# Attention with routing: the order of GpSimd's bias, gathers and dispatches in a batch

### What is the reference?

```python
x = x + 0.5 * _L0_ffn_ref(_layernorm(x), gate_w, w1, w2)    # 16 experts, top 2, capacity 1280
x = x + _L0_attn_ref(_layernorm(x), W_qkv, b_qkv)           # causal, one head of 256
x = x + 0.5 * _L0_ffn_ref(_layernorm(x), gate_w, w1, w2)
# _L0_ffn_ref: sigmoid(xf @ gate_w.T), top_k, a slot = expert * capacity + rank within it,
#   padded[slot] = x;  h = gelu(padded @ w1);  out = (h @ w2)[slot] * weight, summed over the 2 picks
# _L0_attn_ref: q, k, v = split(x @ W_qkv.T + b_qkv);  softmax(causal(q k.T) / 16) @ v
```

### Which lines change?

Four things are changed. GpSimd adds `bias(b, 1)` ahead of `gather_y(b+1, 1)` and the dispatches, not behind them. The sixteen dispatches of a batch are issued in two halves of eight, the second behind `gather_y(b+2, 0)`. In the last batch, GpSimd's `pool_scale` moves behind `pool_gates(b-1)`. And the routing of the last but one batch is made within the last batch's steps: VectorE's `dve_choose` in step 6, TensorE's `pe_rank` in step 7, ahead of the last product, and `dve_place` ahead of the last statistics and residual.

```diff
-    def pool_send(self, pool, c):
-        pool.wait_ge(self.gate_ok, c + 1)
-        ...
-        for g in range(PICKS):
-            k, j = g // TPC, g % TPC
+    def pool_send(self, pool, c, k):
+        if k == 0:
+            pool.wait_ge(self.gate_ok, c + 1)
+            ...
+        for j in range(TPC):
+            g = k * TPC + j
             pool.indirect_dma_start(
...
                 def body(b):
                     if routed(b):
                         r.pool_scale(pool, b - 1)
+                    bias(b, 1)
                     if b < end:
                         gather_y(b + 1, 1)
                     if b > 1:
-                        r.pool_send(pool, b - 2)
-                    bias(b, 1)
+                        r.pool_send(pool, b - 2, 0)
                     if b < end:
                         scale(b + 1)
                         bias(b + 1, 0)
-                    else:
-                        r.pool_scale(pool, b)
                     if b < end - 1:
                         gather_y(b + 2, 0)
+                    if b > 1:
+                        r.pool_send(pool, b - 2, 1)
                     if routed(b):
                         r.pool_gates(pool, b - 1)
...
-                r.pool_send(pool, end - 1)
+                r.pool_scale(pool, end)
+                for k in range(TOPK):
+                    r.pool_send(pool, end - 1, k)
                 r.pool_gates(pool, end)
-                r.pool_send(pool, end)
+                for k in range(TOPK):
+                    r.pool_send(pool, end, k)
...
+                        if b == end and i == TPC - 1:
+                            r.pe_rank(pe, b - 1)
...
                     mix(b, TPC - 1)
-                    if b is end:
-                        r.pe_rank(pe, b - 1)
...
-                        if routed(b) and b < end and i == 7:
+                        if routed(b) and i == (7 if b < end else 6):
                             r.dve_choose(dve, b - 1)
...
+                    else:
+                        r.dve_place(dve, b - 1)
                     route_stats(b, TPC - 2)
                     residual(b, TPC - 1)
                     route_stats(b, TPC - 1)
-                    if b is end:
-                        r.dve_choose(dve, b - 1)
-                        r.dve_place(dve, b - 1)
```

More of the change, by code:

```diff
@@ L473, in pool_gates @@
                            float(c * SEQ - 1), None, ALU.add).then_inc(self.gate_ok, 1)
-    def pool_send(self, pool, c):
-        pool.wait_ge(self.gate_ok, c + 1)
-        pool.wait_ge(self.padded, 2)
-        pool.wait_ge(self.chain, c * self.CHAIN + self.CHAIN)
-        pool.wait_ge(self.normed, (c + 1) * TPC)
-        for g in range(PICKS):
-            k, j = g // TPC, g % TPC
+    def pool_send(self, pool, c, k):
+        if k == 0:
+            pool.wait_ge(self.gate_ok, c + 1)
+            pool.wait_ge(self.padded, 2)
+            pool.wait_ge(self.chain, c * self.CHAIN + self.CHAIN)
+            pool.wait_ge(self.normed, (c + 1) * TPC)
+        for j in range(TPC):
+            g = k * TPC + j
             pool.indirect_dma_start(
```

### Where does the old version spend its time?

One profiled execution on the slowest core, in us unless ns is written; L12 is line 12 of the kernel. 1 busy time (PEld: TensorE's weight loads), 2 busy tenths in 40 slices (PEclk: granted clock), 3 DMA queues, 4 the chain that ended last, 5 costly groups with the idle time before them and its releaser, 6 DMA issues. The chain is left out here.

```text
span 1706.0 us, 32392 instructions
## 1 busy us (share of the span) xinstructions
PE 1462.6 (86%) x10972; PEld 1381.0 (81%) x10973; DVE 1089.8 (64%) x2829; ACT 690.2 (40%) x1348; POOL 836.8 (49%) x809
## 2 busy tenths in 40 slices
PE   5896899999999946899797797979259999999996
PEld 4674899999999945788686686868259999999995
DVE  4998656666676635777575575755246666776763
ACT  3431334443444414455344353434124444454442
POOL 2434733343344133544655747434726555676665
PEclk9999999999999977999898898989579999999998
DMA  4440656566566443343442334412257676777753
GB/s 151 147 131 25 199 178 191 178 194 200 162 214 190 140 162 98 124 131 109 139 137 92 130 107 148 127 44 90 94 154 149 127 148 122 154 132 159 158 92 44
DMA packets 186175, 233.33 MB, mean 137 GB/s; under 512 B 15328, under 2 KB 164320, under 8 KB 186080
## 3 DMA queue, kind: packets, MB, share of 16 engines
q1 hardware_dynamic: 143072, 154.44, 28.7%
q0 software_dynamic: 43008, 77.63, 20.6%
HBM read 121.00 MB, written 111.02 MB: 136 GB/s over the span
## 5 line engine op out<-in xcount | busy, mean ns | idle before, releaser
L877 POOL DMA_INDIRECT out<-m_yo,m_xg x160 | 262.3, 1639 | 194.4 <-ACT m_yo L1059 126.7
L1004 PE MATMUL psum<-m_w2h,m_hh 128*128 128x256 f32 x1092 | 310.9, 285 | 0.0
L1004 PE MATMUL psum<-m_w2l,m_hh 128*128 128x256 f32 x1092 | 308.9, 283 | 0.0
L1004 PE MATMUL psum<-m_w2h,m_hl 128*128 128x256 f32 x1092 | 308.9, 283 | 0.0
L867 POOL DMA_INDIRECT m_xg<-rows,m_gidx x160 | 166.4, 1040 | 223.4 <-ACT m_yo L1054 191.3
L1044 ACT ACTIVATE m_h<-psum 128x512 f32<-128x512 f32 x320 | 189.1, 600 | 192.0 <-PE psum L977 189.9
L1077 DVE TENSOR_TENSOR m_xl<-psum,m_xh 128x512 fp32r<-128x512 f32 x160 | 110.3, 689 | 198.2 <-ACT m_xh L1036 197.9
L977 PE MATMUL psum<-m_xh,m_w1h 128*128 128x256 f32 (+1 forms) x1112 | 235.6, 293 | 0.6 <-DVE m_xl L1077 0.6
L1089 DVE TENSOR_TENSOR m_hl<-m_h,m_hh 128x512 fp32r<-128x512 f32 x320 | 222.7, 696 | 11.0
L977 PE MATMUL psum<-m_xl,m_w1h 128*128 128x256 f32 (+1 forms) x1112 | 224.7, 284 | 0.0
L977 PE MATMUL psum<-m_xh,m_w1l 128*128 128x256 f32 (+1 forms) x1112 | 224.5, 284 | 0.0
(11 more groups left out here) (210 smaller groups left out, 3029.4 us busy)
## 6 DMA issues: line engine op xcount, KB each, us to landing
rows<-m_empty SPq DMA_DIRECT2D x16, 1440.0 KB
m_xg<-rows SPq DMA_DIRECT2D x80, 288.0 KB, 3.3
y<-m_yo SPq DMA_DIRECT2D x80, 256.0 KB, 2.3
raw<-w SPq DMA_DIRECT2D x32, 512.0 KB, 5.1
m_raw<-w SPq DMA_DIRECT2D x32, 512.0 KB, 5.2
r_xc<-x SPq DMA_DIRECT2D x16, 512.0 KB, 4.2
rows<-r_xn SPq DMA_DIRECT2D x8, 1024.0 KB, 7.2
at_xa<-x SPq DMA_DIRECT2D x16, 512.0 KB, 5.2
```

What stands on the lines that cost most here:

```text
L877: pool.indirect_dma_start(stream[:, :], bass.IndirectOffsetOnAxis(xg[j % NXG][:, t, TOKEN:TOKEN + 1].bitcast(U32), axis=0), yo[b][:, t, :] ...
L1004: last = pe.matmul(out, a[p][:, f, t * P:(t + 1) * P], b[w][:, f, :], start=(n == 0), stop=(n == 3 * FC - 1))
```

### How fast was the old version?

| | before |
|---|---|
| time, median of 3 runs | 1708.35 us (1708.25 to 1708.77) |
| the profiled execution's own time | 1707.72 us |
| its span in the profile | 1706.0 us |
| TensorE busy over the span | 1462.6 us (86%) |
| VectorE / ScalarE / GpSimd busy | 64% / 40% / 49% |
| TensorE busy, 200 to 500 us (first experts) | 298.2 of 300 us |
| TensorE busy, 700 to 800 us (attention, batches 0 to 2) | 95.9 of 100 us |
| TensorE busy, 900 to 1000 us (attention, batches 3 to 4) | 80.4 of 100 us, granted clock 0.91 |

### What was predicted before the run?

The prediction took TensorE in batches 2 to 6 to be limited by GpSimd's order: batches falling from 72.46 to about 63.5 us, 9 us in each of five, save 45 us, giving 1663 us, range 1649 to 1678.

### What happened to the run time?

New time over old: 0.9732, so faster.

| | before | after |
|---|---|---|
| time, median | 1708.3 us (1707.55 to 1708.77) | 1662.4 us (1659.34 to 1665.55) |
| ratio to before | | 0.9732, 95% interval 0.9713 to 0.9751 |
| the profiled execution's own time / span | 1707.72 / 1706.0 us | 1665.55 / 1663.8 us |
| TensorE busy, 900 to 1000 us | 80.4 us, clock 0.91 | 89.9 us, clock 0.93 |

What follows compares the result with a forecast made beforehand.

Steps and rivals of the forecast that it cites:

- The wait named and its size: Batches 2 to 6: TensorE's product waits for tile 4's residual, 47.3 us in 7 waits; VectorE 8.15 us for GpSimd's bias.
- about 3 us more of later scale and lower clock: Behind the residual's wait: ScalarE's later scale and first products at a lower clock, about 3 us, vanishing with that wait.
- the 61.5 predicted: Batch shown, 72.46 us long, could become about 61.5 us with the bias wait gone, before the new slots wait.
- What takes it away: GpSimd's bias put ahead of the second gather should remove the residual's wait, and about 3 us behind it.
- what gives part back: Second eight dispatches end 55.4 us after the scale, landing at about 57; VectorE's next slots must wait for all sixteen.
- The wait for the slots: VectorE's slots, due near 54 us, wait some 3 us for dispatches landed at about 57; query and key splits come late.
- The length of a batch: Each batch closes at about 63.5 us instead of 72.46: 9 us gained in each of five batches, 45 us.
- GpSimd's work fits: GpSimd's work still fits into the shortened batch of about 63.5 us.
- The last two batches: Their reordering counted as near zero: earlier dispatch against choosing and placing inside the steps.

### Why was the prediction right in time, and wrong in what it credited?

**The main cause.** Two waits stood side by side behind GpSimd's sixteen dispatches, 20.4 us in a row: VectorE's residual waited for the bias of the residual rows, and ScalarE's norm of the next batch waited for its scale, 15.0 to 17.2 us a batch. TensorE needs both, one product apart, and lost 7.6 to 9.9 us in each of batches 2 to 6, all of it at the residual as long as that came so late. The change takes both waits away, the one by the bias put ahead, the other by letting the scale out after eight dispatches. With the bias moved ahead alone the kernel took 1700.8 us, 7.8 us less than before; with the halves alone, the bias behind the first of them, 1669.35 us, 39 us less; with both, 1662.4 us. With the bias ahead and the sixteen dispatches in one block behind the scale it took 1661.91 us, so that it is the order, and not the halves, that carries the gain: both the bias and the scale have to come out early. What the scale put ahead alone would bring, with the bias left behind all sixteen dispatches, no run shows.

**The wait named and its size: right.** The prediction read 47.3 us of TensorE's waits for the residual, 8.15 us of VectorE's idle time behind the bias, and about 3 us more of later scale and lower clock. (What waits for the residual of tile 4 is TensorE's product of tile 5; the prediction called it the fifth product of a step.) Behind that wait TensorE's granted clock was 0.50 in the kernel before (1045 to 1050 us), and a matmul took 0.41 us where the same one took 0.28 us ahead of it. The wait for the residual is 3.4 us after the change. A new wait came, VectorE's for the table of slots; with two such tables in turn it goes as well, and batches 2 to 6 take 59.4 to 62.0 us, near the 61.5 predicted.

**What takes it away: wrong step.** The prediction had the wait vanish because the bias goes ahead of the second gather, "and with it about 3 us behind it: the later scale that ScalarE waits for". The halves appear only as what gives part back. The runs show that the scale's wait does not go with the bias's: with the bias ahead and the block of sixteen whole, ScalarE still waited 13.9 to 14.8 us a batch for the scale, TensorE waited 7.5 to 8.4 us a batch for ScalarE's norm, and 7.8 us were gained of 45.9. The scale was not a small matter behind the bias: in the kernel before, ScalarE waited 14.95 us for it in the batch whose rows are shown. That wait is not on TensorE's list, where the residual covers it. The sum came out because the change lets the scale out as well, by the halves; that it did so without the prediction counting on it was luck.

**The wait for the slots: right in kind, the size too small.** VectorE writes the slots of a batch only when all sixteen dispatches have landed. Predicted were slots due 54 us after the batch's first scale, dispatches landed at about 57, and some 3 us of waiting. In batch 2 of the changed kernel the slots were ready at 52.4 us (842.37 - 790.00) and written at 57.1 (847.13 - 790.00): 4.8 us, and 5.3, 6.5 and 4.9 us in the three batches that follow. The Trainium skill, in "DMA: Bandwidth & Descriptors", section "Anatomy of one DMA — SWDGE (gpsimd) path", puts most of a DMA's fixed cost of about 2 us into the confirmation of the last byte. In the trace 1.6 us pass from the end of the last dispatch's issue (1040.72) to the write of the slots (1042.32), which is in keeping with it; what part of them is the confirmation no run here shows. In batch 6, which gathers nothing ahead, there is no such wait and the batch takes 60.9 us. With two tables of slots in turn, so that this wait is gone, the kernel took 1644.3 us: one table costs 18.1 us, nearly twice what the prediction took off for it (2 us in each of five batches).

**The length of a batch: right, in part by luck.** 63.5 us were predicted for each of batches 2 to 6, and 63.7 measured on average in the profiled execution (318.6 / 5). Two errors cancel within it: without the wait for the slots the batches run at 60.2 us on average, not at 61.5, and with it four of them take 62.5 to 66.7 us, not 63.5.

**GpSimd's work fits: right.** In the changed kernel GpSimd still sits more than 5 us before the first scale of batches 3 to 6, and with two tables it does the same 42 us of work in batches of 59.4 us. In the traces here every scale, bias and dispatch starts in the order of GpSimd's list, and the price of a wait is what stands ahead of it. The Trainium skill says in "TensorE: Matmul & The Clock Gate", section "Architectural detail: the array is 16× 32×32, not 1× 128×128", that GpSimd is strictly first in, first out for each of the Q7 cores that it is made of; the order of the starts agrees for the engine as a whole, and what its cores do singly the traces do not show.

**The last two batches: right.** The routing made within the last batch's steps was counted as near zero. With that part alone put into the kernel before, it took 1707.34 us, with an interval of the ratio from 0.9982 to 1.0001.

### What carries over to other kernels?

When several engines wait for one engine's list, look at each of their waits on it, also at those that don't show on the engine that bounds: here a second wait of nearly the same length, one product later, took over as soon as the first was gone. Put the short instructions that others wait for ahead of long runs of DMA issues in such a list, and check what each move makes late. When the readers of a table that is rewritten once a round are moved later in the round, try two copies of it; here that was worth 18 us more, 40% of what the change itself gained.

### What did the runs show of the hardware?

A stall of a few microseconds can cost TensorE's clock, but does not every time. In the changed kernel TensorE waits for the late splits of query and key at the end of batches 2 to 5. After 2.25 us of it in batch 2 the matmuls kept their pace; after 4.01 us in batch 4 they ran at half the clock (timeline of TensorE: start us, us, instruction):

```profile
850.13 0.39 PE L1367 MATMUL psum<-at_wh,at_xTh 128*128 128x256 f32 x1 [2.25 <-DVE at_qkl L1605]
850.35 0.28 PE L1367 MATMUL psum<-at_wl,at_xTh 128*128 128x256 f32 x1
```

```profile
979.31 0.58 PE L1367 MATMUL psum<-at_wh,at_xTh 128*128 128x256 f32 x1 [4.01 <-DVE at_qkl L1605]
979.69 0.42 PE L1367 MATMUL psum<-at_wl,at_xTh 128*128 128x256 f32 x1
```

```profile
980.00:985.00 5.00, 5.00 (x26) 0.50 0.69 211
```

The last line is TensorE's window behind that second stall (us, busy, granted clock, DMA share, GB/s): the granted clock is 0.50, the 1.2 GHz level, where it had been 1.00. After 2.80 us (batch 3) and 2.37 us (batch 5) it fell too, though not at once: the first matmuls behind the stall kept their pace, and then the granted clock was 0.50, from 914 to 916 us and from 1047 to 1049 us. (Over the five microseconds from 915 and from 1045 it is 0.82 and 0.66 on the mean, a mixture of the two levels.) Batches 4 and 5, which begin at the lower level, are the ones of 66 us: in batch 5 the gather, which waits for VectorE's first sums, starts 11.8 us after the scale (993.43 - 981.64), in batch 3 9.3 us (861.73 - 852.46), and the dispatches come later by as much. Batch 6 begins at the lower level as well and takes 60.9 us, but it has no wait for the slots; so the lower clock alone does not make the 66 us, and its share was not measured. Whether the clock falls differently from one execution to the next, and whether that makes the executions lie 6 us apart, is not shown: there is a trace of only one execution of the change, and executions of the kernel before lie 5 us apart as well.
